# A gated cross-attention and 16-expert block on one core: the opening and the end written anew, all eight chunks written out, and the steps of each chunk placed by tables

## The chip, the core and the metric

The kernel runs on one core of a Trainium2 chip. TensorE (PE) multiplies matrices, VectorE (DVE), ScalarE (ACT) and GpSimd (POOL) do the work between the products, SyncE (SP) issues most of the DMAs. The metric is the device time of one execution in microseconds (us); lower is better.

## The reference, cut to what matters

```python
x = x + tanh(g_xattn[0]) * xattn(layernorm(x), itok, ctx)       # x: 32 x 128 x 128
x = x + tanh(g_ffn[0]) * ffn(layernorm(x), ...)

def xattn(x, layer_idx, weight):                                # one 128x128 matrix for each position
    return einsum('bsd,sod->bso', x, weight[layer_idx])

def ffn(x, router_W, router_b, sW1, sb1, sW2, sb2, eW1, eb1, eW2, eb2):   # 15 experts, one shared
    shared = relu(x @ sW1 + sb1) @ sW2 + sb2
    probs = softmax(x @ router_W + router_b)
    cw = the three largest of probs in each row, the others 0
    ye = einsum('neh,ehd->ned', relu(einsum('nd,edh->neh', x, eW1) + eb1), eW2) + eb2
    return shared + einsum('ned,ne->nd', ye, cw)
```

## The kernel before

The 4096 tokens are worked in eight chunks of 512 (16 positions of 32 rows). For a chunk the kernel normalizes its rows, transposes them (`transpose_xn`), multiplies the rows of each position by that position's matrix (`cross`), adds (`add_cross`), normalizes again (`stats2_of`, the root on POOL, `norm2`), transposes (`transpose_xn2`), and splits the result into a high part (`hi_x2`, ACT) and a low part (`lo_x2`, DVE) in fp32r. The router's product gives logits; DVE picks the three largest probabilities (`shift_logits`, `probabilities`, `top_three`, `gates`). The gates are transposed, stored to DRAM (`write_gates`) and read back spread over all 128 partitions (`spread_gates`), in groups of experts; in chunk 0 the first six are spread by a product with `selector` instead (`spread_directly`).

An expert u takes two times three matmuls of 128x512: `first` gives z from the high and low parts of x and of w1; DVE makes t = max(z, -b1) * gate (`scale`), ACT its high part (`t_hi`), POOL its low part `t_lo` (DVE for the experts in `DVE_LO`), and `second`, five experts later (`LAG`), adds t times w2 into `y_bank`. There are four z banks and eight t slots: `first` of expert u waits for `scale` of u - 4, and a low part waits until its slot was used. `finish_y` adds the offsets that come from the biases; ACT copies y, PE transposes it, DVE adds it to x (`add_y`), SP stores it.

Every engine runs its own list in order. While chunk c's experts run, the steps of the chunks c+1 and c+2 are put between them at the expert numbers of the tables `A_USUAL` and `B_USUAL`; the statistics of the chunks 3 to 7 lie in chunk 0 (`LATE_STATS`). The chunks 1 to 4 run in a loop of two bodies, the others are written out.

The opening, ahead of the first expert: SP and ACT load x of chunk 0 and the 32 position matrices (rows of 512 B), then biases, weights and the rest of x. PE transposes the matrices (L591), ACT and DVE copy them to `ctxT`. Chunk 0's cross product reads `ctxT` by register (L483); for later chunks SP gathers the matrices (L273). The offsets, both normalizations, the router, the choice of gates for chunk 0, and the low parts of w1 (DVE, L1099) and w2 (POOL, L403) all come before the first `first`.

## Time and profile before

| | |
|---|---|
| three runs | 267.07, 265.63, 266.29 us; median 266.29 |
| span of the profiled execution | 264.0 us |
| what lies around the span (median less span) | 2.3 us |
| busy: PE, DVE, ACT, POOL | 237.7, 198.2, 135.6, 150.5 us |
| DMA | 46.14 MB, mean 175 GB/s |

The profile lists no time of its own for the profiled execution beside its span, so sums are made against 264.0 and the 2.3 us are carried along unchanged. Matmuls overlap in the records: a 128x512 one shows 0.39 to 0.40 us, while the next starts 0.23 us after it. The distance between starts is the price, not the duration. PE at work in nine tenths of the span does not say where the other tenth lies; for that the stages are read one by one.

### The profile page before, as it was taken

Reading aid. Unit: us, or ns where it says so; the run is one execution under the profiler, and the core shown is the slowest. Engines: PE = TensorE matmul, PEld = TensorE weight load, DVE = VectorE, ACT = ScalarE, POOL = GpSimd, SP = SyncE. Lnnn points to the kernel's source line nnn. Section 1 sums busy time; section 2 is a strip of 40 time slices with the busy share of each in tenths; the row PEclk is TensorE's granted clock in tenths of the full one; section 3 lists DMA queues with packets and bytes.
Section 4 is the critical chain, followed back from the end, with each engine's and each line's share of the span. In section 5 each row is a group of like instructions: output and inputs, shape, how many; then the busy total and the mean of one; then the engine's idle time right before and its main releaser. Section 6 shows DMA issues by size and latency. Waiting matters only on the chain.

```text
span 264.0 us, 5117 instructions
## 1 busy us (share of the span) xinstructions
PE 237.7 (90%) x1297; PEld 191.5 (73%) x1297; DVE 198.2 (75%) x556; ACT 135.6 (51%) x259; POOL 150.5 (57%) x128
## 2 busy tenths in 40 slices
PE   0886559897999999999999999999999989999992
PEld 0786547665877888788878887888888868887881
DVE  4356885999996988698859976997698868766641
ACT  1454407834565377537752775277537544444430
POOL 5106332656765468546853685369547855675760
PEclk9998555997999999999999999999999999999999
DMA  6999923930993069706960696059406911770101
GB/s 169 240 273 227 212 81 95 322 108 13 344 312 94 12 188 351 258 12 192 363 235 9 175 369 245 8 171 367 176 15 206 357 66 44 260 338 2 41 1 40
DMA packets 32423, 46.14 MB, mean 175 GB/s; under 512 B 3833, under 2 KB 26394, under 8 KB 29458
## 3 DMA queue, kind: packets, MB, share of 16 engines
q1 hardware_dynamic: 32016, 45.77, 55.2%
q10 hardware_dynamic: 386, 0.13, 0.3%
q8 instruction: 8, 0.13, 0.2%
q14 instruction: 13, 0.11, 0.1%
HBM read 36.21 MB, written 2.34 MB: 146 GB/s over the span
## 4 chain that ended last, share of the span: by engine, by line
PE 59%; DVE 14%; POOL 7%; issue 7%; SPq 5%; ACT 4%; DMA 2%; ACTq 0%; DVEq 0%; POOLq 0%
PE y_bank L441 9%; PE z L441 9%; PE y_bank L442 9%; PE y_bank L443 8%; PE z L443 8%; PE z L442 8%; POOL t_lo L426 6%; DVE t_all L989 2%; PE att_bank L470 2%; ACT xn L686 2%; SPq L317 2%; DVE bn L842 2%; DMA x_sb<-in_x 2%; DVE shift L858 1%; PE flip_bank L495 1%
## 5 line engine op out<-in xcount | busy, mean ns | idle before, releaser
L426 POOL TENSOR_TENSOR t_lo<-t_all,t_hi 128x512 fp32r<-128x512 f32 x96 | 125.6, 1316 | 76.4 <-ACT t_hi L755 67.4
L755 ACT ACTIVATE t_hi<-t_all 128x512 fp32r<-128x512 f32 x128 | 79.4, 628 | 91.7 <-DVE t_all L989 81.9
L989 DVE SCALAR_TENSOR_TENSOR t_all<-z,neg_b1T,gates_all 128x512 f32<-128x512 f32 x120 | 87.6, 745 | 26.1 <-PE z L443 22.5
L441 PE MATMUL z<-x_hi,w_hi 128*128 128x512 f32 x128 | 54.9, 429 | 0.0
L441 PE MATMUL y_bank<-t_hi,w_hi 128*128 128x512 f32 x128 | 51.8, 404 | 1.3 <-ACT y_sb L731 1.3
L443 PE MATMUL z<-x_hi,w_lo 128*128 128x512 f32 x128 | 51.5, 402 | 0.0
L442 PE MATMUL y_bank<-t_lo,w_hi 128*128 128x512 f32 x128 | 51.1, 399 | 0.0
L442 PE MATMUL z<-x_lo,w_hi 128*128 128x512 f32 x128 | 51.0, 399 | 0.0
L443 PE MATMUL y_bank<-t_hi,w_lo 128*128 128x512 f32 x128 | 50.8, 397 | 0.0
L998 DVE TENSOR_TENSOR t_lo<-t_all,t_hi 128x512 fp32r<-128x512 f32 x32 | 25.7, 802 | 7.1 <-ACT t_hi L755 6.9
L390 POOL TENSOR_TENSOR rstd<-var_eps,minus_half 128x4 f32<-128x4 f32 x16 | 17.1, 1066 | 24.4 <-DVE var_eps L853 14.5
L441 PEld LDWEIGHTS y_bank<-t_hi,w_hi 128*128 128x128 f32 x128 | 24.1, 188 | 8.7 <-ACT y_sb L731 2.1
L686 ACT ACTIVATE xn<-x_sb,shift,rstd 128x128 f32<-128x128 f32 (+1 forms) x64 | 27.4, 483 | 4.7 <-DVE shift L858 4.7
L443 PEld LDWEIGHTS z<-x_hi,w_lo 128*128 128x128 f32 x128 | 24.6, 192 | 6.1
L441 PEld LDWEIGHTS z<-x_hi,w_hi 128*128 128x128 f32 x128 | 24.7, 193 | 5.6 <-issue 1.0
L443 PEld LDWEIGHTS y_bank<-t_hi,w_lo 128*128 128x128 f32 x128 | 24.3, 190 | 5.9
L442 PEld LDWEIGHTS y_bank<-t_lo,w_hi 128*128 128x128 f32 x128 | 24.4, 190 | 5.5
L442 PEld LDWEIGHTS z<-x_lo,w_hi 128*128 128x128 f32 x128 | 24.8, 194 | 4.2
L591 PE MATMUL z<-ident,gates_all 128*128 128x128 f32 x32 | 7.0, 398 | 7.7 <-DMA gates_all<-in_ctx 7.7
L591 PEld LDWEIGHTS z<-ident,gates_all 128*128 128x128 f32 x32 | 6.0, 212 | 8.3 <-issue 6.6
L961 DVE SCALAR_TENSOR_TENSOR out_sb<-small_bank,scales,x_sb 128x512 f32<-128x512 f32 x8 | 5.9, 741 | 5.1 <-PE small_bank L582 5.0
L511 PE MATMUL small_bank<-router_parts,x_hi 128*128 128x32 f32 x32 | 7.6, 263 | 2.3 <-ACT x_hi L708 1.5
(102 smaller groups left out, 243.1 us busy)
## 6 DMA issues: line engine op xcount, KB each, us to landing
gates_all<-gates_scratch SPq DMA_DIRECT2D x15, 1024.0 KB, 7.3
...
ctx_of_pos<-ctxT SPq DMA_DIRECT2D x112, 64.0 KB, 4.9
...
```

The lines of the kernel that those rows point to most:

```text
L390: pool.tensor_tensor(rstd, veps, minus_half[:, 0:veps.shape[-1]], ALU.pow).then_inc(rsd, 1)
L426: pool.tensor_tensor(t_lo[n][:, :], t[n], t_hi[n][:, :].bitcast(F32), ALU.subtract).then_inc(t_lo_made_pool, 1)
L441: nc.tensor.matmul(ps_out, wh, xh, start=start, stop=False)
L442: nc.tensor.matmul(ps_out, wh, xl, start=False, stop=False)
L443: return nc.tensor.matmul(ps_out, wl, xh, start=False, stop=stop)
L511: nc.tensor.matmul(small_bank[:, i * 2 * NE:(i + 1) * 2 * NE], x2_hi[p][:, sl], router_parts[:, :, :].rearrange("p h e -> p (h e)"), start ...
L591: mm = nc.tensor.transpose(z[m % Z_BANKS][:, i * P:(i + 1) * P], ctx_raw[:, m * TILES + i, :], ident[:, :])
L686: last = nc.scalar.activation(dst[:, i, :], x_sb[:, at, :].rearrange("p a d -> p (a d)"), ACT.Identity, bias=nmr[:, own], scale=rstd[:, own])
L755: nc.scalar.activation(t_hi[n][:, :], t[n], ACT.Copy).then_inc(t_hi_made, 1)
L961: nc.vector.scalar_tensor_tensor(out_sb[p][:, :, :].rearrange("p i d -> p (i d)"), small_bank[:, :], scales[:, 1:2], x_of(c), ALU.mult, AL ...
L989: nc.vector.scalar_tensor_tensor(t[n], z[u % Z_BANKS][:, :], neg_b1T[:, u:u + 1], gates_all[:, u - 1, :], ALU.max, ALU.mult).then_inc(t_re ...
L998: nc.vector.tensor_tensor(t_lo[n][:, :], t[n], t_hi[n][:, :].bitcast(F32), ALU.subtract).then_inc(t_lo_made_dve, 1)
```

## The change

- **Chunks.** All eight are written out. The steps of chunks 1, 2, 3 and 4 that lie in chunks 0 and 1 have tables of their own (`AB_1`, `A_2`, `AB_2`, `A_3`, `LATE_4`); from chunk 2 on `A_USUAL` and `B_USUAL` stand as before, and the statistics of chunk c+3 come in chunk c (`LATE`).
- **Opening.** The matrices are loaded in rows of 4 KB. Chunk 0's x is loaded by ACT alone, chunk 1's between the matrices, chunks 4 to 7 by SP inside chunk 0. The matrices of the chunks 0 and 1 are picked by copies on DVE (8) and ACT (24 of 32) instead of L483 and SP's gather. DVE normalizes the early rows. Chunk 0 is added, normalized, transposed and split in two halves. `keep_awake` puts 30, 14 and 2 transposes of the unit matrix on PE. The first five `first` stand ahead of chunk 0's gates; the offsets lie in the experts 11 to 13 of chunk 0. The low parts of w1 and w2 are made in pieces on POOL and DVE beside the first experts.
- **Each chunk.** t of the shared expert is made by ACT (`shared_t`) instead of DVE, eps is added by POOL instead of DVE, and the offsets enter `y_bank` first instead of last. The gates come in five groups (2, 2, 4, 3, 4 experts); four experts are spread by PE in chunk 0, not six.
- **Low parts on DVE.** Experts 0, 1, 5 in chunk 0; 1, 5, 9, 13 in the chunks 1 to 6 as before; 11, 13, 15 in chunk 7.
- **End.** y of the last chunk is copied, transposed, added and stored in two halves, one on SP's queue and one on ACT's.

```diff
...
+    AB_1 = dict(stats2=1, rsqrt2=2, shift2=4, norm2=3, transpose2=7, hi=6, lo=7, router=8, logits=8, exps=8, choose=9,
+                transpose3=13, copy3=12)
+    A_2 = dict(stats1=3, means1=4, rsqrt1=5, shift1=6, norm1=6, transpose1=10, copy1=9, cross=11, add=12, stats2=13,
+               rsqrt2=15)
...
-    LATE_STATS = {3: 2, 4: 4, 5: 6, 6: 9, 7: 11}
...
-    GROUP = [range(0, 2), range(2, 6), range(6, 10), range(10, E)]
+    GROUP = [range(0, 2), range(2, 4), range(4, 8), range(8, 11), range(11, E)]
...
-    DVE_LO = [1, 5, 9, 13]
...
+    def dve_lo(c):
+        return [0, 1, 5] if c == 0 else [11, 13, 15] if c == LAST else [1, 5, 9, 13]
...
+            gather(2, range(0, 10))
+            write_gates(0)
...
+            spread_gates(0, range(DIRECT + 1, len(GROUP)))
+            gather(2, range(10, POS))
+            for c in range(4, NCHUNK):
+                load_x(sp, c)
...
+            def pick(c, n):
+                return nc.scalar.activation(ctx_of_pos[c][:, n, :],
+                                            ctxT[:, bass.ds(at[c * POS + n - 2 * TILES], 1), :].rearrange("p a o -> p (a o)"),
+                                            ACT.Copy)
...
+            keep_awake(30, y_bank)
+            for m in range(CTX_BANKS):
                 transpose_ctx(m)
...
+            cross_first(0)
+            cross_first(1)
+            keep_awake(14, z[3])
+            transpose_first(0)
...
+            keep_awake(2, z[3])
+            transpose_first(1)
+            first_two()
+            first(0, 2)
+            first(0, 3)
+            cross(1)
+            first(0, 4)
+            transpose_gates(0)
+            spread_directly(0)
+            second(0, 0)
+            spread_directly(1)
...
```

Where the first expert stands on PE, before (z, y and the flip, att and small banks are PSUM; `gates_tok` holds the gates, `selector` spreads them):

```order
L513 MATMUL small_bank<-router_parts,x_lo 128x16
L628 MATMUL z<-ident,off_blocks 80x128
L470 MATMUL att_bank<-ctx_of_pos,xnT 32x128 x16
L525 MATMUL flip_bank<-ident,gates_tok 112x128 x4
L441 MATMUL z<-x_hi,w_hi 128x512
L442 MATMUL z<-x_lo,w_hi 128x512
L443 MATMUL z<-x_hi,w_lo 128x512
L568 MATMUL y_bank<-gatesT_parts,selector 128x512
```

The same place on PE now, from the second half of chunk 0's cross product to the router:

```order
L459 MATMUL small_bank<-ctx_of_pos,xnT 32x128 x8
L645 MATMUL z<-ident 128x128 x14
L486 MATMUL flip_bank<-ident,xn 128x128 x2
L661 MATMUL z<-ident,b1rows 128x16
L662 MATMUL z<-ident,b2rows 128x16
L645 MATMUL z<-ident 128x128 x2
L486 MATMUL y_bank<-ident,xn 128x128 x2
L564 MATMUL z<-x_hi,w_hi 128x512 x2
L517 MATMUL small_bank<-router_parts,x_hi 128x32
L519 MATMUL small_bank<-router_parts,x_lo 128x16
```

The first expert's matmuls (now L564) moved ahead of the router, and the choice of gates moved behind five of them.

ACT's list between the position matrices and the first gates, before:

```order
L779 ACTIVATE ctxT<-z 128x512 x2
L800 ACTIVATE t_all<-flip_bank 128x4x32 x4
L803 ACTIVATE scales<-scales_in 128x2
L785 ACTIVATE w_hi<-gates_all 128x1024 x2
L686 ACTIVATE xn<-x_sb,shift,rstd 128x128 x4
L785 ACTIVATE w_hi<-w_raw 128x1024
L700 ACTIVATE xnT<-flip_bank 128x512
```

And now, the last picks (`ctx_of_pos<-ctxT`, 24 in all, each behind a register instruction) and what is queued behind them:

```order
L855 ISA
L855 ACTIVATE ctx_of_pos<-ctxT 128x128
L762 ACTIVATE exps_sb<-logits 128x60
L816 ACTIVATE t_all<-z,biasT 128x512
L826 ACTIVATE t_hi<-t_all 128x512
L844 ACTIVATE w_hi<-w_raw 128x1024
L777 ACTIVATE gatesT_parts<-small_bank 80x512
L805 ACTIVATE gates_all<-flip_bank 128x512
L781 ACTIVATE gatesT<-small_bank 16x512
L805 ACTIVATE gates_all<-flip_bank 128x512
L839 ACTIVATE w_hi<-gates_all 128x1024
```

The exponentials of chunk 0, the shared expert's t and the first gates stand behind all 24 picks.

DVE at the first experts of chunk 0, before (L989 is `scale`, L842 statistics of a later chunk):

```order
L978 TENSOR_SCALAR t_all<-z,neg_b1T 128x512
L858 SCALAR_TENSOR_TENSOR shift<-mean_var,rstd 128x4
L989 SCALAR_TENSOR_TENSOR t_all<-z,neg_b1T,gates_all 128x512 x2
L998 TENSOR_TENSOR t_lo<-t_all,t_hi 128x512
L842 BN_STATS bn<-x_sb 128x6 x4
L889 TENSOR_TENSOR x_lo<-flip_bank,x_hi 128x512
```

And now (L1114 is `scale`, L1123 a low part of t, L1129 of w1, L1135 of w2):

```order
L1087 TENSOR_TENSOR gates_tok<-gates_tok 128x4x15
L1001 SCALAR_TENSOR_TENSOR x_sb<-att_bank,scales,x_sb 128x512
L1123 TENSOR_TENSOR t_lo<-t_all,t_hi 128x512
L1135 TENSOR_TENSOR w_lo<-w_raw,w_hi 128x512
L1114 SCALAR_TENSOR_TENSOR t_all<-z,neg_b1T,gates_all 128x512
L1129 TENSOR_TENSOR w_lo<-gates_all,w_hi 128x512
L1008 BN_STATS bn<-x_sb 128x6 x2
L1114 SCALAR_TENSOR_TENSOR t_all<-z,neg_b1T,gates_all 128x512
L1123 TENSOR_TENSOR t_lo<-t_all,t_hi 128x512
```

Low parts of the weights moved in between the first `scale`s, and the first `scale` stands behind the whole choice of gates.

## Rows read from the trace of the kernel before

**Rows 1.** Stages: busy us (instructions) of each engine, PEclk, DMA share, GB/s
```profile
0.00:39.59 39.59, 23.20 (x155) 20.93 (x156) 24.40 (x87) 14.48 (x29) 13.04 (x20) 0.81 0.86 200
39.59:71.60 32.01, 28.69 (x142) 21.74 (x140) 28.34 (x112) 18.55 (x38) 18.00 (x16) 0.86 0.53 170
71.60:98.94 27.34, 27.02 (x155) 21.34 (x153) 23.23 (x61) 15.67 (x31) 16.64 (x14) 1.00 0.51 160
98.94:125.43 26.49, 26.49 (x154) 21.36 (x153) 21.60 (x57) 15.57 (x32) 16.99 (x14) 1.00 0.62 204
230.79:258.33 27.54, 27.16 (x118) 21.37 (x116) 15.32 (x22) 11.23 (x18) 17.72 (x14) 1.00 0.24 94
258.33:264.00 5.67, 0.66 (x4) 0.42 (x4) 0.75 (x1) 0.60 (x1) 0.00 (x0) 0.98 0.19 46
```
**Rows 2.** Timeline of PE in chunk 2: start, length, instruction
```profile
104.74 0.40 PE L443 MATMUL y_bank<-t_hi,w_lo 128*128 128x512 f32 x1
104.97 0.18 PE L511 MATMUL small_bank<-router_parts,x_hi 128*128 128x32 f32 x1
...
105.78 0.66 PE L453 MATMUL flip_bank<-ident,xn 128*128 128x128 f32 x4
106.19 0.47 PE L441 MATMUL z<-x_hi,w_hi 128*128 128x512 f32 x1
...
107.98 1.08 PE L470 MATMUL att_bank<-ctx_of_pos,xnT 128*32 128x128 f32 x32
```
**Rows 3.** The chain that ended last, in the opening: start, length, engine and line
```profile
13.97 4.27 DMA x_sb<-in_x
...
21.92 0.76 DVE x_sb L876
...
22.70 0.89 DVE bn L882 x4
...
24.34 1.02 POOL rstd L390
...
25.39 2.31 DVE shift L858
...
27.72 1.66 ACT xn L686 x4
...
32.27 2.35 DVE var_eps L853
```
**Rows 4.** Timeline of POOL beside that chain
```profile
25.32 2.35 POOL L403 TENSOR_TENSOR w_lo<-w_raw,w_hi 128x1024 fp32r<-128x1024 f32 x1
```
**Rows 5.** DMA in two stretches (columns as in rows 1)
```profile
12.00:14.00 2.00, 2.00 (x11) 2.00 (x10) 0.87 (x2) 1.41 (x4) 0.00 (x0) 1.00 0.96 271
...
48.00:50.00 2.00, 1.31 (x10) 1.29 (x11) 1.97 (x8) 1.75 (x5) 1.15 (x2) 1.00 1.09 411
```
**Rows 6.** Timeline of ACT in the opening: four pieces of 128x128 each
```profile
11.29 1.64 ACT L686 ACTIVATE xn<-x_sb,shift,rstd 128x128 f32<-128x128 f32 x4
...
15.46 0.78 ACT L800 ACTIVATE t_all<-flip_bank 128x128 f32<-128x128 f32 x4
```
**Rows 7.** ACT's register instructions at L686 in the loop: ns min/median/max
```profile
L686 ACTq FUSED_REGOPS  x18: 43/74/83, 76.0 to 156.2; - x18
```
**Rows 8.** DVE's low parts of t: ns min/median/max
```profile
L998 DVE TENSOR_TENSOR t_lo<-t_all,t_hi x32: 673/692/1371, 46.3 to 253.2; 128x512 fp32r<-128x512 f32 x32
```
**Rows 9.** Timeline of the end: SP's four stores
```profile
260.48 1.72 SPq L310 DMA_DIRECT2D out_dram<-out_sb  x4
```
**Rows 10.** Timeline of SP: the gathers of chunks 1 and 2
```profile
20.96 19.02 SPq L273 DMA_DIRECT2D ctx_of_pos<-ctxT  x26
```
**Rows 11.** The page's DMA issues: KB each, median us from issue to landing
```profile
gates_all<-gates_scratch SPq DMA_DIRECT2D x15, 1024.0 KB, 7.3
```
**Rows 12.** Stretches of low granted clock (columns as in rows 1)
```profile
26.00:44.00 18.00, 12.29 (x69) 9.73 (x69) 14.24 (x55) 6.49 (x14) 6.03 (x4) 0.50 0.57 133
...
62.00:66.00 4.00, 4.00 (x12) 3.11 (x11) 3.86 (x16) 2.67 (x5) 2.29 (x2) 0.57 0.10 21
```

More of the change, by code:

```diff
@@ L280, in write_gates @@
[L280 to L297 removed]
+                sp.wait_ge(gatesT_copied, c + 1)
@@ L339, in beside @@
-            def beside(c, left=NCHUNK):
-                if left > 3:
-                    at = matrices_of(after(after(after(c))))
-                    gather(after(after(after(c))), at, range(0, POS // 2))
-                if c[1] > 0:
-                    store(before(c))
-                if left > 1:
-                    write_gates(after(c))
-                    spread_gates(after(c), range(0, len(GROUP) - 1))
-                if left > 3:
-                    gather(after(after(after(c))), at, range(POS // 2, POS))
-                if left > 1:
-                    spread_gates(after(c), range(len(GROUP) - 1, len(GROUP)))
@@ L354, in _ @@
[L354 to L363 removed]
+            sp.dma_start(w2_raw[:, 0, :], sW2).then_inc(w2_loaded[0], 16)
+            sp.dma_start(w2_raw[:, 1:8, :], eW2[0:7].rearrange("e h d -> h e d")).then_inc(w2_loaded[0], 16)
@@ new lines, in _ @@
+            for n in range(len(W2_LO_POOL)):
+                lo_w2(n)
+            for n in range(4, len(W1_LO_POOL)):
+                lo_w1(n)
+            for c in range(NCHUNK):
+                for u in range(NE):
+                    for f, at_step in plan(c):
+                        if at_step.get("rsqrt1") == u:
+                            rsqrt1(f)
+                        if at_step.get("rsqrt2") == u:
+                            rsqrt2(f)
+                    if not on_dve(c, u):
+                        low(c, u)
@@ L529, in first @@
             def first(c, u):
[L531 to L540 removed]
+                p = c % 2
@@ L658, in experts @@
-                    if u == Y_TRANSPOSE and c[1] > 0:
-                        transpose_y(before(c), after(c) if left > 1 else c)
-            experts((0, 0), plan((0, 0)))
-            with pe.Fori(0, LOOPS) as k:
-                for r in (1, 2):
-                    experts((k, r), plan((k, r)))
-            for n, c in enumerate(TAIL):
-                experts(c, plan(c, len(TAIL) - n), len(TAIL) - n)
+                        if at_step.get("transpose3") == u:
+                            transpose_gates(f)
@@ new lines, in _ @@
+            copy_ctx(0)
+            copy_ctx(2)
+            copy_xnT(0)
+            copy_ctx(4)
+            copy_ctx(6)
+            act.wait_ge(ctx_copied_act, CTX_BANKS // 2)
+            act.wait_ge(ctx_copied_dve, CTX_BANKS // 2)
+            for i in range(TILES):
+                for q in (2, 3):
+                    last = pick(0, TILES * q + i)
+                last.then_inc(picked_act, 1)
+            hi_w1(0, 4)
+            copy_xnT(1)
+            for n in range(0, 6):
+                pick(1, n)
@@ new lines, in _ @@
+            hi_first(0)
+            hi_w1(4, 8)
+            hi_first(1)
+            for n in range(6, POS):
+                last = pick(1, n)
+            last.then_inc(picked_second, 1)
+            exps(0)
+            shared_t(0)
+            hi_t(0, 0)
+            hi_w2(0, 8)
+            copy_gates(0)
+            copy_spread(1)
+            hi_w1(8, 16)
+            for c in range(NCHUNK):
+                for u in range(NE):
+                    if c > 0 and u == 0:
+                        shared_t(c)
+                    if c > 0 or u > 0:
+                        hi_t(c, u)
+                    if c == 0 and u in (1, 2):
+                        copy_spread(u + 1)
+                    if c == 0 and u == 1:
+                        hi_w2(8, 16)
+                    for f, at in plan(c):
@@ L828, in _ @@
-            with act.Fori(0, LOOPS) as k:
-                for r in (1, 2):
-                    experts((k, r), plan((k, r)))
-            for n, c in enumerate(TAIL):
-                experts(c, plan(c, len(TAIL) - n))
-            copy_y(c)
+                    if u == Y_COPY and c > 0:
+                        copy_y(c - 1)
+            act.wait_ge(y_added, (LAST + 1) * NE)
+            act.wait_ge(y_transposed, LAST)
+            for half in range(2):
+                own = slice(half * HALF, half * HALF + HALF)
+                nc.scalar.activation(y_sb[:, own], y_bank[:, own], ACT.Copy).then_inc(y_copied, 1)
@@ L1139, in _ @@
-            shifts1(2)
-            experts((0, 0), plan((0, 0)))
-            with dve.Fori(0, LOOPS) as k:
-                for r in (1, 2):
-                    experts((k, r), plan((k, r)))
-            for n, c in enumerate(TAIL):
-                experts(c, plan(c, len(TAIL) - n))
-            add_y(c)
+            shift_logits(0)
+            dve.wait_ge(biases_copied, 2)
+            probabilities(0)
+            top_three(0)
+            gates(0)
+            add_cross(1)
+            low(0, 0)
```

1290 lines of the change are left out of this document (693 added, 597 removed).

## The prediction, made before the changed kernel ran

> **What bounds the kernel now.** I read the stages first [rows 1], cut at the first `first` of a chunk. From 98.94 us on PE has work in every microsecond: chunk 2 takes 26.49 us, PE is busy in all of them, and the chunks 3, 4 and 5 repeat it. So the middle of the kernel is TensorE's own work, and nothing that only moves steps between the other engines can shorten it. The price of that work is read from the distance of starts [rows 2]: 0.23 us for a 128x512 matmul (104.74 to 104.97), 0.81 for a router (104.97 to 105.78), 0.41 for four transposes (105.78 to 106.19), 1.08 for a cross product. The 96 expert matmuls of a chunk are 22.1 us of the 26.49.
>
> What is left to gain lies at both ends. The first expert starts at 39.59 us, and PE's 23.2 busy us until then are transposes and small products, at a granted clock of 0.50 from 26 to 44 us [rows 12]. Chunk 0 takes 32.01 us although it holds only 11 of the 16 `second`, and DVE is busy in 28.34 of them: there DVE is the bound. Chunk 1 is nearly normal (27.34). The end, 5.67 us after the last expert matmul, is copies, transposes, an add and stores in a row. Last I read the chain that ended last [rows 3], to see what makes the opening long: chunk 1's x lands at 18.24 (13.97 plus 4.27), DVE works on it before it adds chunk 0's cross product at 21.92, one small DVE instruction takes 2.31 us while POOL makes a low part of w2 in 2.35 us [rows 4] (started 0.07 us apart, ended together), another takes 2.35, and then come logits and gates before PE starts an expert.
>
> **The change, part by part.** The sum goes by six stages, against the span of 264.0 us; 2.3 us around the span are added at the end.
>
> *Opening, 39.6 to 22.0 us.* Chunk 0's cross product now needs the matrices in `ctxT` and the picks. Matrices and x of two chunks are 2.5 MB. In the old opening the DMA moved 271 GB/s, with 411 GB/s at its best later [rows 5]; counted from 2 us, so the data are there at 8.3 to 11.5 us, and with the last transposes and copies behind them `ctxT` is whole at about 14.5. A pick is a 128x128 copy with a register instruction ahead of it: between 0.20 us (a quarter of 0.78) and 0.41 (a quarter of 1.64) [rows 6] plus 0.07 [rows 7]; I take 0.35, nearer the copies' row with the register work doubled. ACT's first eight cost 2.8 us, so the second half of the cross product ends at about 17.8. From there two ways lead to the first expert. On DVE and POOL: half an add (0.4), half the statistics with their means (0.7), eps and the root on POOL (1.2, of which 1.02 is measured), normalization (0.4), transpose and high part (0.8) [rows 3]: 3.5, and up to 1.0 more because the two halves' roots stand in line on POOL: 22. On ACT: a copy (0.6), six more picks (2.1), two halves of the high part and 512 columns of w1 (1.2): 21.7. The two meet, and I take 22.0. With picks of 0.27 and 0.48 the eight plus six before it make 20.9 and 23.8; with late loads 26. What is removed against the old chain is the wait for chunk 1's x, the two blocked DVE instructions (4.7), ACT's 1.66, and all of logits and gates, which now lie behind the first matmul.
>
> The `keep_awake` transposes run while PE would wait for loads and picks; if the 30 run at 0.2 us each they end at 8 us, before the matrices can be transposed in full, so I count them at nothing; without that cover each further microsecond of them is a microsecond of opening.
>
> The Trainium skill (DMA: Bandwidth & Descriptors, Specifications) says that transfers of 512 B or more already run at line rate. By that rule 4 KB rows bring nothing over the old rows of 512 B, so the data would be there at the late end, 11.5 instead of the middle, 9.9, and the sum would be 1.6 longer: 251.2. The two stretches of rows 5 differ more than that rule allows, though not in row length alone.
>
> *Chunk 0, 32.0 to 34.0 us.* DVE stays the bound. From its 28.34 us I take the statistics of three of the five late chunks (1.3 each: 0.89 and the means [rows 3]), two low parts of t (0.69 each [rows 8]) and the shared expert's t (0.7): 6.0 less. I add the choice of chunk 0's gates (about 4.2 of the 5.0 us between 34.62 and 39.59), four low parts of weights of 128x512 (2.8), and chunk 1's add and statistics (2.0): 9.0 more. That is 31.3 us of DVE. At the old share (28.34 of 32.01) it would take 35.4; since eps moved to POOL and with it the kind of instruction that stood blocked for 2.35 us, I take 34.0. The lower bound is PE: 27 thirds of experts at 0.69, two routers, two cross products, four transposes of four, four spreads, fifteen offset columns: 18.6 + 1.6 + 2.2 + 1.6 + 0.9 + 1.7, about 27. The upper one is 38, with 15 small DVE waits of a quarter microsecond for the direct gates that ACT copies behind its picks.
>
> *Chunk 1, 27.3 as before.* PE's work grows by one offset matmul (0.23); DVE loses late statistics. *Chunks 2 to 6, 131.9 as before* (98.94 to 230.79): PE works without a gap, t of the shared expert on ACT (0.6 of some 11 idle us a chunk) and eps on POOL (under 0.3 of 9.5 idle) are hidden by that; if POOL or ACT lost that room, the price is a PE wait of their excess. The low parts 1, 5, 9, 13 stay where they were. *Chunk 7, 27.5 to 27.2:* y is copied one expert earlier, so the 0.38 us in which PE stands (27.54 less 27.16 [rows 1]) go. The three low parts on DVE (11, 13, 15) cost nothing, DVE is busy in 15.3 of 27.5.
>
> *End, 5.7 to 4.9.* Half an add and half a transpose leave the path (0.6), and the four stores of 1.72 us [rows 9] are split over two queues, which lets the first half run beside the second; one more instruction in each step gives 0.3 back. Bounds 4.4 and 5.7.
>
> Sum: 22.0 + 34.0 + 27.3 + 131.9 + 27.2 + 4.9 = 247.3, with 2.3 around it 249.6 us, 16.7 under the median of 266.29.
>
> **The rivals.**
> (a) *PE becomes the bound in chunk 0.* If DVE's waits vanish with the blocked instructions, chunk 0 takes 28: 243.6. For it speaks that the five `first` ahead of the gates give DVE a start; against it DVE's 31 us.
> (b) *SP is late with chunk 1's gates.* Behind the gates of chunk 0, SP's list now holds 6 gathers, the 16 loads of chunks 4 to 7 and 8 gathers before `write_gates(1)`. A gather costs 0.73 (19.02 by 26 [rows 10]), a load at least 0.43 (as a store) and at most 0.73: 17 to 22 us. Begun at about 34, that ends at 51 to 56, when chunk 1 begins, and a megabyte of gates takes 7.3 to land [rows 11]. The four z banks and the `second` of chunk 0 still to do cover about 5: up to 4 us of wait, 253.6.
> (c) *DVE and POOL block one another.* Seven DVE instructions of chunk 0 (three low parts of t, four of weights) read two SBUF tensors while POOL makes low parts. The row says that this is rare: 0.69 in the median and 1.37 once at worst [rows 8]. If each were held as that one was, 0.68 more, chunk 0 grows by 4.8: 254.4. The Trainium skill (SBUF: State Buffer, Who interferes with whom) states it as a rule: a DVE instruction with two SBUF inputs contends with a GpSimd instruction that reads SBUF, and the later one blocks fully; by the median here it seldom does.
> (d) *The clock.* PE stands for some 2 us twice between first expert and gates; if the granted clock falls to half there as it did at 62 to 66 us after an idle stretch [rows 12], 6 us of PE work at 0.43 instead of 0.23 cost up to 3: 252.6.
> (e) *The work is only moved.* Gates, weights and offsets pile up behind the first matmul and chunk 0 takes 44: 259.6. DVE's 31 us speak against it.
> (f) *Slower than before: the picks.* All 24 picks of ACT stand ahead of chunk 0's exponentials, the shared t and the gates. If one costs 1.1 us instead of 0.35, 24 of them cost 18 more and the kernel takes 267.6; from about 1.05 each the change loses. The dearest row near it is 0.41 plus 0.07, and even SP's gather through DMA costs 0.73 to issue.
>
> **How the numbers follow.** My forecast, 249.6 (246 to 253 by its own bounds, opening and chunk 0 partly making up for one another): 0.61. (a) 0.12, (b) 0.08, (c) 0.05, (d) 0.06, (e) 0.05, (f) 0.03. The range 243.0 to 257.0 holds all but (e), (f) and a small part of (a). A difference of 0.5%, 1.3 us, is about what a measurement of this kernel can tell from no change. Faster by more: all but (f) and a little, 0.95; within it 0.02; slower 0.03.
>
> **What would show it.** In the new profile: the first expert matmul at 21 to 24 us; ACT's picks under 0.5 us from start to start; chunk 0 at 33 to 36 us with DVE busy in nine tenths of it; chunk 1 within 1 us of 27.3; the chunks 2 to 5 at 26.4 to 26.6 with PE busy throughout; under 5.2 us after the last expert matmul. The prediction is wrong if the chunks from 2 on have gaps on PE, or if the opening stays above 28 us.

## The result and the profile after

The changed kernel takes 263.67 us in the median of eight runs (262.7 to 265.6), the kernel before 266.2 in runs beside them: a ratio of 0.9905, 95% interval 0.9879 to 0.9931. That is 1% faster, where 249.6 us (6% faster) was forecast, and outside the range of 243 to 257. The traces of e1, c4 and c5 come from executions over 1.5% longer than the shortest of the same kernel; the ratios leave such executions out.

The stages of the kernel after, in the order of [rows 1]: opening, the chunks 0 to 3, chunk 6, chunk 7, end.

```profile
core 0: us, PE busy (x) PEld busy (x) DVE busy (x) ACT busy (x) POOL busy (x), PEclk, DMA share, GB/s
0.00:25.41 25.41, 18.33 (x125) 16.47 (x125) 13.21 (x58) 9.53 (x27) 7.33 (x23) 0.87 0.76 218
25.41:69.04 43.63, 34.22 (x213) 25.79 (x213) 33.02 (x107) 23.74 (x50) 23.32 (x25) 0.92 0.43 131
69.04:97.57 28.53, 26.88 (x156) 21.59 (x157) 22.67 (x73) 16.02 (x32) 17.81 (x17) 1.00 0.55 183
97.57:125.36 27.79, 26.41 (x154) 21.37 (x153) 21.53 (x65) 17.33 (x35) 18.47 (x18) 1.00 0.69 229
125.36:151.59 26.23, 26.23 (x155) 21.42 (x154) 21.05 (x65) 16.11 (x31) 18.20 (x17) 1.00 0.61 203
204.04:228.90 24.86, 24.86 (x118) 20.20 (x117) 19.61 (x47) 13.12 (x23) 17.03 (x14) 1.00 0.51 185
228.90:256.30 27.40, 26.93 (x119) 21.35 (x117) 14.04 (x20) 12.54 (x21) 18.97 (x15) 1.00 0.25 97
256.30:260.90 4.60, 0.49 (x4) 0.20 (x2) 0.88 (x2) 0.00 (x0) 0.00 (x0) 0.84 0.23 57
```

The opening gave 14.2 us (39.59 to 25.41) and chunk 0 took 11.6 of them back (32.01 to 43.63). Chunks 1 and 2 took 2.5 more; the chunks 3 to 7 and the end gave 3.0. Read chunk 0's row closely: no engine is busy in more than 34.2 of its 43.6 us, and PE's clock is below 1. So no engine's amount of work fills the stage. PE's own list there and behind it shows where it stands (the last column is the wait ahead of an instruction and who ended it; "issue" where the view names nobody):

```profile
start us, us, engine line op out<-in xcount [idle before <-releaser]
37.92 0.76 PE L555 MATMUL z<-x_hi,w_hi 128*128 128x512 f32 x1 [2.01 <-DVE t_all L1114]
38.49 0.63 PE L556 MATMUL z<-x_lo,w_hi 128*128 128x512 f32 x1
38.91 0.63 PE L557 MATMUL z<-x_hi,w_lo 128*128 128x512 f32 x1
...
44.45 0.63 PE L496 MATMUL flip_bank<-ident,xn 128*128 128x128 f32 x4 [1.31 <-ACT xn L734]
...
49.10 0.25 PE L517 MATMUL small_bank<-router_parts,x_hi 128*128 128x32 f32 x1 [2.63 <-issue]
...
68.94 0.31 PE L638 MATMUL small_bank<-ident,off_blocks 128*80 128x128 f32 x1 [1.95 <-DVE off_blocks L1147]
...
79.24 0.50 PE L605 MATMUL y_bank<-gatesT_parts,off_rows 80*128 80x512 f32 x1 [1.65 <-ACT y_sb L798]
...
107.89 1.08 PE L477 MATMUL att_bank<-ctx_of_pos,xnT 128*32 128x128 f32 x32 [1.38 <-issue]
```

All PE waits of chunk 0 together are 9.4 us (43.63 less 34.22). Behind the first of them the distance of starts is 0.42 us (38.49 to 38.91), not the 0.23 of [rows 2]: the clock is at its lower level (columns of the next rows as in the first view, PEclk third from the end).

```profile
38.00:40.00 2.00, 2.00 (x5) 1.61 (x6) 1.97 (x9) 0.47 (x1) 0.47 (x3) 0.50 1.02 414
40.00:42.00 2.00, 1.86 (x6) 1.13 (x5) 2.00 (x7) 1.12 (x2) 2.00 (x2) 0.76 1.03 352
50.00:52.00 2.00, 2.00 (x9) 1.66 (x9) 1.73 (x5) 0.53 (x2) 1.81 (x2) 0.80 0.45 105
52.00:54.00 2.00, 2.00 (x6) 1.52 (x6) 1.89 (x7) 0.82 (x2) 0.69 (x1) 0.50 0.52 114
54.00:56.00 2.00, 2.00 (x14) 1.67 (x13) 1.26 (x14) 0.94 (x2) 0.59 (x1) 0.85 0.30 86
```

Time by what the clock lacked of 1 makes 1.0, 0.5, 0.4, 1.0 and 0.3: 3.2 us. What is left, 34.2 less 3.2, is 31 us of PE work. Who holds PE up is seen in DVE's list, here beside three POOL instructions (the last one stands for two low parts):

```profile
36.04 0.69 DVE L1129 TENSOR_TENSOR w_lo<-gates_all,w_hi 128x512 fp32r<-128x512 f32 x1 [1.36 <-ACT w_hi L839]
...
37.04 0.73 DVE L1114 SCALAR_TENSOR_TENSOR t_all<-z,neg_b1T,gates_all 128x512 f32<-128x512 f32 x1
...
41.95 0.15 DVE L1020 SCALAR_TENSOR_TENSOR shift<-mean_var,rstd 128x4 f32<-128x4 f32 x1
...
46.52 1.22 DVE L942 SCALAR_TENSOR_TENSOR shift<-mean_var,rstd 128x4 f32<-128x4 f32 x1 [0.33 <-POOL rstd L362]
47.66 0.74 DVE L1114 SCALAR_TENSOR_TENSOR t_all<-z,neg_b1T,gates_all 128x512 f32<-128x512 f32 x1
48.32 0.68 DVE L1027 TENSOR_TENSOR x_lo<-flip_bank,x_hi 128x512 fp32r<-128x512 f32 x1
...
67.33 1.27 DVE L1144 CAST off_blocks<-off_whole_T 128x16 fp32r<-128x16 f32 x1
```

```profile
45.17 1.31 POOL L362 TENSOR_TENSOR rstd<-var_eps,minus_half 128x4 f32<-128x4 f32 x1
46.46 1.26 POOL L398 TENSOR_TENSOR t_lo<-t_all,t_hi 128x512 fp32r<-128x512 f32 x1
...
66.05 2.51 POOL L398 TENSOR_TENSOR t_lo<-t_all,t_hi 128x512 fp32r<-128x512 f32 x2 [3.81 <-ACT t_hi L826]
```

At 36.04 DVE stands for a weight's high part from ACT, with the `scale` that PE needs two places behind it. At 46.52 chunk 2's `shift1_of`, needed by nobody yet, waits for POOL's root and is then held until POOL's low part ends (1.22 us; the like instruction at 41.95 took 0.15), with chunk 1's `x_lo` behind it, for which the router waits. At 67.33 a cast of the offsets ends with POOL's low part too (its twin behind it takes 0.16 us), ahead of PE's wait of 1.95 us.

Five small DVE instructions of chunk 0 end like this, within 0.1 us of the end of a low part of t on POOL: this shift, one each of logits and gates (0.98 and 1.19 us where the same lines take 0.22 and 0.21 elsewhere) and two casts. Together they take 4.9 us more than the like instructions that were not held.

### The profile page after: what moved, and what is told of

Its sections match the earlier page's. It is cut to its first block, busy times and chain, and to the rows that moved or that the text cites. A ratio compares the mean times of both kernels' runs of the same rounds, so it can differ in the third digit from the quotient of the medians.

```text
span 260.9 us, 4773 instructions
## 1 busy us (share of the span) xinstructions
PE 236.8 (91%) x1339; PEld 191.2 (73%) x1339; DVE 187.3 (72%) x552; ACT 139.9 (54%) x277; POOL 156.3 (60%) x153
## 4 chain that ended last, share of the span: by engine, by line
PE 63%; issue 10%; POOL 10%; DVE 9%; ACT 4%; DMA 2%; ACTq 1%; DVEq 0%; POOLq 0%
POOL t_lo L398 9%; PE z L555 8%; PE y_bank L584 8%; PE y_bank L582 8%; PE y_bank L583 8%; PE z L557 8%; PE z L556 8%; DVE t_all L1114 2%; PE att_bank L477 2%; DMA x_sb<-in_x 2%; DVE bn L930 1%; PE flip_bank L448 1%; PE z L645 1%; PE z L434 1%; PE small_bank L631 1%
## 5 line engine op out<-in xcount | busy, mean ns | idle before, releaser
L398 POOL TENSOR_TENSOR t_lo<-t_all,t_hi 128x512 fp32r<-128x512 f32 x98 | 127.2, 1310 | 67.9 <-ACT t_hi L826 66.0
L1114 DVE SCALAR_TENSOR_TENSOR t_all<-z,neg_b1T,gates_all 128x512 f32<-128x512 f32 x120 | 88.0, 742 | 38.3 <-PE z L557 34.6
L555 PE MATMUL z<-x_hi,w_hi 128*128 128x512 f32 x126 | 53.5, 424 | 2.4 <-DVE t_all L1114 2.4
L557 PE MATMUL z<-x_hi,w_lo 128*128 128x512 f32 x126 | 50.0, 397 | 0.0
L556 PE MATMUL z<-x_lo,w_hi 128*128 128x512 f32 x126 | 49.6, 394 | 0.0
L557 PEld LDWEIGHTS z<-x_hi,w_lo 128*128 128x128 f32 x126 | 23.9, 190 | 5.5
L1123 DVE TENSOR_TENSOR t_lo<-t_all,t_hi 128x512 fp32r<-128x512 f32 x30 | 23.2, 775 | 3.9 <-ACT t_hi L826 3.9
L734 ACT ACTIVATE xn<-x_sb,shift,rstd 128x128 f32<-128x128 f32 x28 | 12.2, 483 | 3.0 <-DVE shift L1020 2.7
L722 ACT ACTIVATE xn<-x_sb,shift,rstd 128x128 f32<-128x128 f32 x24 | 10.4, 483 | 3.4 <-DVE shift L942 3.4
L930 DVE BATCH_NORM_STATS2 bn<-x_sb 128x6 f32<-128x128 f32 x32 | 6.9, 278 | 5.6 <-DMA x_sb<-in_x 5.6
L362 POOL TENSOR_TENSOR rstd<-var_eps,minus_half 128x4 f32<-128x4 f32 x8 | 9.3, 1163 | 0.7
L477 PE MATMUL att_bank<-ctx_of_pos,xnT 128*32 128x128 f32 x224 | 7.6, 275 | 1.4 <-issue 1.4
```

Of the source, the lines that this page charges most:

```text
L398: pool.tensor_tensor(t_lo[n][:, :], t[n], t_hi[n][:, :].bitcast(F32), ALU.subtract).then_inc(t_lo_made_pool, 1)
L477: mm = nc.tensor.matmul(att_bank[32 * q:32 * q + 32, i * D:(i + 1) * D], xnT[:, i, 32 * q:32 * q + 32], ctx_of_pos[c % 2][:, TILES * q + i ...
L555: nc.tensor.matmul(zu, w1_hi[:, u, :], x2_hi[p][:, :], start=True, stop=False)
L556: nc.tensor.matmul(zu, w1_hi[:, u, :], x2_lo[p][:, :], start=False, stop=False)
L557: nc.tensor.matmul(zu, w1_lo[:, u, :], x2_hi[p][:, :], start=False, stop=True).then_inc(z_done, 1)
L734: last = nc.scalar.activation(xn2[:, i, :], x_sb[:, c * TILES + i, :], ACT.Identity, bias=shift2[:, i:i + 1], scale=rstd2[:, i:i + 1])
```

## The experiments

Every kernel but the c-series is the changed kernel with the one change that its name and its lines below give. Theory A: steps of chunk 0 (in e4, of the chunks 1 and 2) stand in the wrong place of lists that are worked in order. B: DVE's amount of work is the bound. C: the clock. The ratio is to the kernel before, run beside them (after: 0.9905, chunk 0 at 43.63). The last column is of one execution each and moves with the clock: where PE's list of chunk 0 is unaltered it lies between 42.0 (e6) and 46.8 (e10). From chunk 3 to chunk 6 all traces agree to 0.03 us a chunk.

| | ratio, 95% interval | first expert, chunk 0 in the trace |
|---|---|---|
| e1 shift later | 0.9802 (0.9764 to 0.9840) | 25.95, 46.03 |
| e2 w1 later | 0.9886 (0.9842 to 0.9930) | 25.63, 43.58 |
| e3 offsets later | 0.9869 (0.9830 to 0.9909) | 26.40, 41.43 |
| e4 chunks 1 and 2 | 0.9822 (0.9786 to 0.9858) | 25.18, 46.64 |
| e5 PE kept busy | 0.9830 (0.9772 to 0.9888) | 23.79, 42.05 |
| e6 more DVE work | 0.9930 (0.9893 to 0.9967) | 25.71, 42.02 |
| e7 Tanh late | 0.9879 (0.9836 to 0.9922) | 23.38, 43.62 |
| e8 low parts on POOL | 0.9920 (0.9887 to 0.9954) | 24.79, 46.52 |
| e9 rows of 512 B | 0.9999 (0.9959 to 1.0039) | 26.69, 46.68 |
| e10 no keep_awake | 1.0045 (1.0014 to 1.0076) | 26.10, 46.84 |
| c1 four orders | 0.9767 (0.9730 to 0.9804) | 26.26, 38.98 |
| c2 and the opening | 0.9654 (0.9625 to 0.9683) | 24.39, 40.67 |
| c3 more orders | 0.9641 (0.9602 to 0.9679) | 23.79, 39.36 |
| c4 c3 kept busy | 0.9625 (0.9595 to 0.9655) | 24.02, 44.01 |
| c5 last order | 0.9731 (0.9680 to 0.9783) | 23.14, 42.04 |

**Four orders, one at a time.**

```diff
e1, A_2:   -shift1=6, norm1=6     +shift1=7, norm1=7
e2, DVE:   -if c == 0 and u == 1: +if c == 0 and u == 2:
                lo_w1(0)
```

> One table entry: chunk 2's shift and first normalization in chunk 0 at expert 7 instead of 6, so that they stand behind chunk 1's low part of x in DVE's list. Theory A (chunk 0 is long because steps stand in the wrong place of lists that are worked in order): PE's wait of 2.63 us before chunk 1's router shrinks to under 1 us and the half-clock stretch behind it (7 matmuls at 0.43 instead of 0.23 us, 1.4 us) goes; chunk 0 takes 40.0 to 42.0 us instead of 43.6, the kernel 260 to 262.5 instead of 263.7. Theory B (DVE's amount of work is the bound of chunk 0): the same work in another order, chunk 0 stays within 0.4 us of 43.6, the kernel at 263.7.

> DVE's low part of w1 in chunk 0 one expert later, behind the third scale instead of ahead of it, so that the scale does not wait with it for ACT's high part. Theory A: PE's wait of 2.01 us at 36 to 38 us shrinks to about 0.3, its half-clock stretch (1.4 us) goes, and the normalization of chunk 1 comes over 1 us earlier; chunk 0 takes 40.0 to 42.0 us, the kernel 260 to 262.5. If the time won is only waited for at the next step (the direct gates, chunk 1's transposes or router), chunk 0 stays above 43. Theory B: no change, 43.6 and 263.7.

e1 is 1.0% below the changed kernel's ratio (2.7 us): its router no longer waits. In its trace the clock spoils it: half-clock stretches stand under the first experts (26 to 33 us) and, in place of after's two, in one long piece behind the wait of 2 us that stayed.

```profile
38.00:42.00 4.00, 1.93 (x7) 1.33 (x8) 2.64 (x7) 3.83 (x6) 1.93 (x2) 1.00 0.44 129
42.00:50.00 8.00, 6.76 (x19) 4.18 (x19) 6.79 (x23) 5.04 (x10) 6.70 (x8) 0.55 1.01 350
50.00:58.00 8.00, 8.00 (x29) 6.67 (x28) 4.99 (x17) 3.68 (x8) 4.89 (x4) 0.59 0.51 134
```

e2 moved its wait without gaining: the 2.01 us shrank to 0.12, but 1.56 came up one expert later (the low part, itself 1.22 us long, now stood ahead of the next scale) and 1.18 after that. Its own clause for that case held, chunk 0 stayed at 43.58. Taken alone this could be read as theory B.

```diff
e3, PE:    -if c == 0 and u == NE - 1: +if c == 1 and u == 1:
                transpose_offsets()
   DVE:    -if c == 1 and u == 1:      +if c == 1 and u == 2:
                copy_offsets()
e4, A_3:   -norm1=3               +norm1=4
   SP:     -gather(c + 3, range(0, POS // 2))
           +gather(c + 3, range(0, POS if c == 1 else POS // 2))
           (and no second half of it for c == 1)
```

> The transposition of the offsets in chunk 1 after expert 1 instead of at the end of chunk 0, and their copy one expert later. Theory A: PE's wait of 1.95 us at 67 to 69 us goes, since the experts of chunk 1 run meanwhile: 261.5 to 262.2 for the kernel. Rival: chunk 1's first expert waits for its low part of x at that place anyway, or chunk 1's offset product waits for the copy: the time stays at 263.7 and the wait is found up to 5 us later. Theory B: no change.

> Two edits for the chunks 1 and 2: ACT normalizes chunk 3 one expert later, behind the copy of y instead of ahead of it, and SP issues all 16 gathers of chunk 4 ahead of the store of chunk 0, not half of them behind chunk 2's gates. Theory A: PE's wait of 1.65 us at 79 us and its wait of 1.38 us at 107.9 us both go, chunk 1 takes 26.8 to 27.3 us instead of 28.5, chunk 2 26.3 to 26.5 instead of 27.8, the kernel 260.5 to 261.2. Rival: the gathers delay the store of chunk 0 and chunk 2's gates behind it, and chunk 1 or 2 waits for gates instead: no gain. Chunk 0 is as before, 43.6, in all theories.

e3's wait of 1.95 us is gone from chunk 0 (41.43), a wait of 1.59 ahead of chunk 2's transposes stands in chunk 1 instead, and 0.4% is not separable from nothing: its rival. e4 took away both waits it aimed at (chunk 2 at 26.33 us) for 0.8%, 2.2 us. So what the view called "issue" at 107.89 was SP's gather of chunk 4, whose second half stood behind chunk 2's gates.

**Is it DVE's work?**

```diff
e6, DVE:   +if c == 0 and u in (10, 12, 13, 14):
           +    nc.vector.tensor_copy(out_sb[0][:, :, :], x_sb[:, 0:TILES, :])
e8:        -[1, 5, 9, 13]         +[13]       (experts whose low part DVE makes, chunks 1 to 6)
```

> Four more DVE copies of 128x512 (about 0.7 us each, 2.7 us together) in chunk 0, behind the scales of the experts 10, 12, 13 and 14; the result does not use them. Theory B (DVE's amount of work bounds chunk 0): 2.5 to 3 us more, 266.2 to 266.7. Theory A (order and waits; DVE is idle for 10.6 of chunk 0's 43.6 us): under 0.8 us more, 263.7 to 264.5.

> In the chunks 1 to 6 DVE makes the low part of expert 13 only, POOL those of 1, 5 and 9 too (18 low parts move from 0.69 us on DVE to 1.27 us on POOL). If PE's own work is the bound there, the chunks 3 to 5 stay at 26.23 us and the kernel at 263.7. Rival: POOL's 15 low parts (19.1 us) and its roots make the second products of a chunk wait, 0.3 us and more a chunk, 265.5 or above. Other rival: fewer DVE instructions that read SBUF twice beside POOL mean fewer held ones, chunks 1 and 2 get up to 1 us shorter each.

The four copies took 2.4 us together (0.42 to 1.14); the kernel is 0.25% (0.7 us) slower than after. The intervals don't separate that from nothing, nor from 1.9 us, but they do from the 2.4 us (0.9%) of B. B falls for the part of chunk 0 in which the copies stand, behind the experts 10 to 14, where DVE waited for PE before (1.10 and 1.83 us); for the first half no run added DVE work. In e8's chunks 3 to 5 nothing changes (26.23 us each), the ratio differs by 0.15% from after: PE is the bound there, and which engine makes these low parts decides nothing. Its chunks 1 and 2 took 27.96 and 27.42 us in the trace, 0.6 and 0.4 less than in after, which would fit its rival of fewer held DVE instructions; the ratio doesn't show it.

**The clock.**

```diff
e5, PE:    +keep_awake(30, y_bank)       ahead of transpose_xn(0)
           +keep_awake(18, small_bank)   ahead of first(0, 6)
           +keep_awake(22, small_bank)   ahead of router(1)
e10, PE:   -keep_awake(30, y_bank), -keep_awake(14, z[3]), -keep_awake(2, z[3])
```

> The changed kernel with transposes of the unit matrix put on PE in three of its waits and nothing else altered: 30 behind the first four banks of matrices (wait of 3.5 us before chunk 0's rows), 18 before the seventh first product (2.0 us), 22 before chunk 1's router (2.6 us). Theory C (a good part of the loss is the granted clock, which falls behind idle stretches; chunk 0 showed 2.8 us of it, the four other traces 3 to 10 us): the waits stay, but no stretch at 0.50 follows them; chunk 0 takes 39.5 to 41.5 us in place of 43.6, the opening 24 to 25 instead of 25.4, the kernel 259.5 to 262 instead of 263.7, and its executions scatter less. Theory A alone (the waits themselves are the loss): no change, or up to 1 us more where the transposes overrun a wait. Theory B (amount of DVE work): no change.

> The changed kernel without its 46 transposes of the unit matrix. If they keep the clock up as they are meant to, the clock stands at 0.50 in more of the opening and of chunk 0's first experts, and the kernel takes 1 to 4 us more: 264.7 to 267.5. If they only fill time (PE's 14 and 2 of them took 3.25 and 0.44 us between the cross product and the first expert), the first expert starts at 25 to 25.4 as now and the time stays at 263.7. Rival: the 14 overrun the wait they stand in, so that without them the opening is 0.7 us shorter: 263.

> The changed kernel once more, unaltered, for a second trace. If the half-clock stretches are tied to the waits, they stand in the same places as in the first (38 to 41 and 51 to 54 us) and chunk 0 takes 43.4 to 43.9 us. If a fall comes at one of several waits by chance, the waits are the same to 0.1 us but the stretches stand elsewhere (in the opening or in the first experts, say) and chunk 0 takes anything from 42 to 46.6 us, as in the traces of kernels that left the place unaltered.

First the stages of e5, then a stretch of e10:

```profile
0.00:23.79 23.79, 18.82 (x154) 16.34 (x154) 13.19 (x58) 9.50 (x27) 7.05 (x23) 1.00 0.82 231
23.79:65.84 42.05, 35.84 (x252) 28.03 (x253) 31.17 (x107) 23.89 (x50) 23.75 (x25) 1.00 0.44 139
65.84:95.92 30.08, 28.42 (x155) 22.80 (x156) 22.79 (x73) 16.00 (x32) 17.75 (x17) 0.94 0.56 189
```

```profile
24.00:28.00 4.00, 3.28 (x13) 2.29 (x12) 1.56 (x6) 3.24 (x13) 3.02 (x5) 0.50 0.39 111
28.00:32.00 4.00, 4.00 (x12) 3.32 (x13) 2.37 (x18) 2.13 (x5) 0.00 (x0) 0.50 0.21 59
```

In e5 the clock stands at 1.00 through opening and chunk 0; both get 1.6 us shorter with the waits of DVE and ACT still there. Of the 3.2 us that the clock lacked in chunk 0 half came back, the rest is now waited for. A fall comes in chunk 1 (0.94, 30.08 us), behind a wait of 1.66. The ratio is 0.75% under after's, the intervals just overlap, and the scatter did not shrink (260.1 to 265.5), against what was expected. Without any such transposes (e10) the kernel is 1.4% (3.7 us) slower than after, and slower than before: 24 to 32 us run at half clock, from the end of the opening into chunk 0's first experts.

The second trace of the unaltered kernel (262.62 us in that run) has the three largest waits of chunk 0 to 0.01 us, chunk 0 at 43.60, and stretches in the same two places, the first one longer. That is no rule, though. In e6, alike up to 54 us, the wait of 2.65 us ahead of the router is followed by no stretch (1.00 from 48 to 56 us); chunk 0 takes 42.0, and chunk 1 30.1 with a fall of its own. And in e4, e8 and e9, which leave PE's list up to chunk 0 as it is, the stretch that after has at 20 to 24 us, under fourteen idle transposes, stands between 26 and 32 us under the first experts, and chunk 0 takes 46.5 to 46.7. Such an execution is 3 us longer in chunk 0; what decides between them was not settled.

The clock goes with the time: of after's eight runs the two longest (265.0 and 265.6 us) are the two with the lowest granted clock over the whole execution, 0.952, and the shortest has the highest, 0.971. In the ten runs of e10 that its ratio is from it is 0.95 in the median, in after's eight 0.965; that its 3.7 us are clock rests on this and on one trace, whose stretch e4, e8 and e9 have too. That the same kernel runs a different number of matmuls at half clock from execution to execution is also what the Trainium skill has (TensorE: Matmul & The Clock Gate, Part 1).

**The opening.**

```diff
e7, ACT:   Tanh of the scales moved from ahead of copy_ctx(0) to behind copy_ctx(6)
    PE:    transpose_xn(0), (1) after banks 5, 7 instead of 3, 5
e9, SP:    -rows.rearrange("(p j) d -> p (j d)", j=ROWS)   +rows.rearrange("(j p) d -> p j d", j=ROWS)
           (copies of the banks contiguous to match)
```

> In the opening, ACT's Tanh of the two scales (whose load lands at 10.9 us, behind all matrices) stands behind its copies of the matrices instead of ahead of them, and PE transposes chunk 0's rows behind six banks instead of four. Theory A: ACT's first copy comes at about 9 instead of 12.6 us, the matrices are whole at 15.5 to 16.5 instead of 18.1, the first expert starts at 23 to 24 instead of 25.4, and the kernel takes 261 to 262.5. Rival: DVE (statistics ahead of its four copies) or the last load of matrices sets the end instead, and the opening is at most 0.5 us shorter: 263.2 to 263.7.

> The position matrices loaded in rows of 512 B (natural order) instead of 4 KB, with the copies of the banks contiguous to match. By the skill's rule (512 B already run at line rate) the last matrices land at 10.4 us as now, give or take 0.3, and the time stays within 0.5 us of 263.7. Rival (each row has a price of its own): the last matrices land 1 us or more later, x with them, and the first expert starts at 26 us or later.

ACT's list of after, then of e7:

```profile
10.89 0.20 ACT L848 ACTIVATE scales<-scales_in 128x2 f32<-128x2 f32 x1 [6.37 <-DMA scales_in<-in_g_ffn]
12.62 1.09 ACT L834 ACTIVATE ctxT<-z 128x512 f32<-128x512 f32 x2 [1.53 <-issue]
...
18.33 1.71 ACT L855 ACTIVATE ctx_of_pos<-ctxT 128x128 f32 x8 [0.93 <-DVE ctxT L959]
```

```profile
8.09 0.60 ACT L834 ACTIVATE ctxT<-z 128x512 f32<-128x512 f32 x1 [1.90 <-PE z L434]
...
14.69 0.20 ACT L863 ACTIVATE scales<-scales_in 128x2 f32<-128x2 f32 x1
16.32 1.31 ACT L853 ACTIVATE ctx_of_pos<-ctxT 128x128 f32 x6 [1.44 <-DVE ctxT L959]
```

In after, ACT waits 6.4 us for the two scales, which SP's queue brings behind all matrices. In e7 the first copy comes 4.5 us earlier, the picks 2.0, the first expert 2.0 (23.38); now DVE's copies end last, as half of the rival said. Of these 2 us only 0.26% of the kernel's time show, less than the intervals tell apart; c2 below, with the same edit and eighteen more idle transposes on top of c1, is 1.1% under c1. In e9 the matrix loads are issued later and take longer (two lines of the view of L285, after, then e9: time of an issue, first and last issue; then issue to landing):

```profile
L285 SPq DMA_DIRECT2D gates_all<-in_ctx x4: 413/428/436, 0.7 to 4.1; - x4
...
DMA to landing us min/median/max: 3.4/5.4/6.5
```

```profile
L285 SPq DMA_DIRECT2D gates_all<-in_ctx x4: 433/517/1086, 0.7 to 6.3; - x4
...
DMA to landing us min/median/max: 4.1/6.2/7.8
```

The last matrices land at 12.4 instead of 10.4 us, the first expert starts 1.3 us later, and the kernel is as slow as the one before. Part of that is the clock stretch in chunk 0 named above: three of its runs are 266.2 to 266.9, one 264.2, and after's shortest is 262.7. If those two are both free of the stretch, the rows cost 1.5 us, about what the opening shows. The transfer itself is slower: the DMA engines are busy throughout in both traces, but move less (last two columns; after, then e9).

```profile
4.00:6.00 2.00, 2.00 (x11) 2.00 (x10) 0.00 (x0) 0.52 (x1) 0.00 (x0) 1.00 1.00 371
6.00:8.00 2.00, 2.00 (x17) 2.00 (x16) 0.00 (x0) 0.00 (x0) 0.00 (x0) 1.00 1.08 339
```

```profile
4.00:6.00 2.00, 2.00 (x19) 2.00 (x18) 0.00 (x0) 0.39 (x1) 0.00 (x0) 1.00 1.10 273
6.00:8.00 2.00, 1.60 (x16) 1.37 (x14) 0.00 (x0) 0.00 (x0) 0.00 (x0) 1.00 1.16 280
```

The first two loads are issued at 0.7 and 1.2 us in both and land 0.7 and 1.7 us later in e9. The last is issued 2.2 us later on top of that; whether the slow transfers hold up the issue, this run doesn't tell.

**Together.** c1 is e1 to e4 in one; c2 adds e7 and 18 idle transposes ahead of the sixth bank; c3 to c5 go on:

```diff
c3:  -lo_w1(0) at u == 2   +lo_w1(0) at u == 4;   AB_2: transpose2=4, hi=3, lo=4
c4:  c3 +keep_awake(8, small_bank) ahead of and behind first(0, 7)
c5:  c3, lo_w1(0) at u == 5;   AB_1: -shift2=4 +shift2=3
```

> The four reorderings together: chunk 2's first normalization, the low part of w1, the transposition of the offsets, and in chunks 1 and 2 the copy of y and the gathers. PE's waits that they aim at are 2.0, 2.6, 1.95, 1.65 and 1.4 us, 9.6 together. Theory A with clock: each edit alone gave less than its wait because the next wait in chunk 0, or a half-clock stretch behind a wait that stayed, took its place; together they leave fewer waits to fall behind, chunk 0 takes 38.5 to 40.5 us, the kernel 256.5 to 259.5. Rival: their single gains only add up (0 to 1.9 us each, 3.4 in all): 260.3. Second rival: the time is taken by chunk 0's offset products, gates and low parts on PE's path whatever the order, and chunk 0 stays above 42: 261 or more.

> c1_orders with ACT's Tanh behind its copies of the matrices, chunk 0's rows transposed behind six banks, and 18 transposes of the unit matrix in PE's wait of 2.2 us before the sixth bank. If the opening's fall of the clock comes from that wait, PE keeps 1.0 from 4 us to the first expert and on to 30 us, the first expert starts at 22.5 to 23.5 us and the kernel takes 254 to 257.5, with less scatter. Rival: the fall comes behind another wait (1.1 us before the cross product, 0.5 before the first expert) and only moves: first expert at 23.4 to 25, the kernel within 1.5 us of c1_orders.

> c2_orders_opening with DVE's low part of w1 behind the scale of expert 4 instead of 2, and chunk 2's second transposition in chunk 1 one expert later. The low part took 1.22 us ahead of the scale that PE's wait of 1.57 us ended on; the second one aims at a wait of 1.58 us in chunk 1. Theory A: both waits shrink to 0.5 us or less and the half-clock stretch of chunk 0 (42 to 51 us, some 4 us lost) comes less or not: 253 to 255.5. Rival (the low part is needed as soon): SP's spreading of the groups that wait for it lands later, and PE waits for gates of expert 8 instead: 257 or more.

> c3_orders_more with 16 transposes of the unit matrix on PE in chunk 0, ahead of and behind the eighth first product, where PE waited 1.57 and 1.18 us in c2_orders_opening. If the clock fell there because PE stood, chunk 0 has no stretch at 0.50 and takes 36.5 to 38 us, the kernel 252 to 254, with a scatter under 1.5 us. Rival: with the waits gone in c3 the transposes only add their 1.6 us: c3's time plus 0.5 to 1.6.

> c3_orders_more with chunk 1's shift on DVE at expert 3 instead of 4, ahead of the low part of w1, which comes at expert 5. In c3's trace PE waits 3.0 us for chunk 1's normalized rows: the shift (1.24 us, held beside POOL) stands behind the low part, although its root was done 1.7 us before. Theory A: that wait shrinks by 2 us or more, chunk 0 takes 36 to 38 us instead of 39.4, the kernel 254 to 256. Rival: the wait moves to the router behind it (its low part of x), the kernel stays at 257.

c1: 0.9767, 1.4% (3.7 us) under after. Its trace has chunk 0 at 38.98 and chunk 2 at 26.37, as theory A had them, but it is one of the shortest executions (258.6 against a median of 259.7); the four ratios alone would add up to 2.4%. That would fit edits that overlap, a wait taken away being partly waited for at the next one; the intervals, added up, don't separate the two sums. c2: 0.9654, 257.3 us, 2.5% below after. Its opening keeps the clock at 1.00, chunk 0 does not:

```profile
0.00:24.39 24.39, 18.14 (x143) 15.27 (x143) 13.12 (x58) 9.61 (x27) 7.05 (x23) 1.00 0.78 225
24.39:65.06 40.67, 35.86 (x211) 26.95 (x212) 29.97 (x102) 23.35 (x49) 21.36 (x22) 0.87 0.41 134
```

0.13 of 40.67 is up to 5.3 us of clock, and 4.8 us (40.67 less 35.86) are waits. c3 and c4 miss their expected 253 to 255.5 and 252 to 254: 0.9641 and 0.9625 are not separable from c2. In c3 the wait only moved (3.0 us ahead of chunk 1's transposes). c5 is worse than all three: the low part of w1 at expert 5 holds back SP, which waits for it before it spreads chunk 0's last gates and goes on to loads, gathers and chunk 1's gates; so DVE, and then PE, stand in chunk 1 (DVE's list, then PE's):

```profile
72.56 0.75 DVE L1116 SCALAR_TENSOR_TENSOR t_all<-z,neg_b1T,gates_all 128x512 f32<-128x512 f32 x1 [2.25 <-DMA gates_all<-gates_scratch]
```

```profile
75.08 0.79 PE L605 MATMUL y_bank<-gatesT_parts,off_rows 80*128 80x512 f32 x1 [2.73 <-DVE off_rows L1154]
```

c2, c3 and c4 beat both kernels; c2, the least of them, the changed one by 2.5% and the one before by 3.5%.

## Why the prediction missed, by its own steps

The forecast was 14.1 us short: opening 3.4, chunk 0 9.6, chunk 1 1.2, around the span 0.5; the chunks 2 to 6 together came out 0.6 lower, chunk 7 0.2 higher, the end 0.3 lower. (The traced execution took 262.7 us, 1.8 of them around its span, and the median lies 1.0 above it; the 0.5 holds both.)

- **Chunk 0, "DVE stays the bound", 34.0.** The step that failed: the stage took 43.63. DVE's busy time looks well counted (31.3 forecast, 33.02 measured), but partly by luck: 4.9 of the 33.0 are the held instructions, so the work itself is about 28. And DVE is busy in 76% of the stage, not nine tenths; in e6 2.4 us more of its work cost 0.7 by the medians. The prediction scaled one engine's busy time; the stage is set by who stands behind whom on four lists (9.4 us of waits, two of the three longest behind a held DVE instruction), by PE's 31 us where 27 were counted, and by 3.2 us of clock. Of PE's 4 us too few 1.4 are offsets; most of the rest, by estimate, are matmuls of 128x512 that stand first behind another kind (0.30 to 0.34 us to the next start, some 13 times) or last before a wait (0.39 to 0.40, 7 times). Even its own upper bound of 38 counted only small waits for gates.
- **Offsets, 1.7 us.** Mis-sized: each column is two instructions, 30 starts 0.10 us apart, 3.1 us (the line of L631: "x30: 164/250/250").
- **Opening, 22.0.** The picks are cheap (0.21 us on ACT, 0.15 on DVE, for the 0.35 taken), so rival (f) fell. The matrices were whole at 18.1 us, not 14.5: what the sum left out was Tanh ahead of ACT's copies, waiting for a load at the back of SP's queue; taking that away gave 2.0 us of the 3.4 (e7).
- **`keep_awake` counted at nothing.** The 30 did not overrun, they end at 7.6 us. The 14 did: at half clock they took 3.25 us (1.75 in e4), so chunk 0's first rows, ready at 22.9 us, were transposed from 23.6, and 0.3 us of that reached the first expert. Still, leaving out all 46 costs 3.7 us (e10): the cover had a price of its own, as far as the clocks show by clock.
- **4 KB rows.** The forecast's middle value against the rule of the Trainium skill (DMA: Bandwidth & Descriptors, Specifications), that rows of 512 B already run at line rate. e9 goes against the rule: with such rows the loads move 273 to 280 GB/s instead of 339 to 371 (4 to 8 us), and the last of the same 2 MB lands 2.0 us later.
- **Chunk 1 as before, chunks 2 to 6 without a gap.** Two waits were missed, 1.65 and 1.38 us, both order (e4). The chunks 3 to 5 are 26.23, 0.26 under before; chunk 6 lost a wait of 0.88. So the small error of the chunks 2 to 6 is luck: chunk 2 is 1.3 longer than before, the others together 1.8 shorter.
- **Rivals.** (e), the work only moved, chunk 0 at 44 and 259.6, had 0.05 and is what happened in size, with an opening later than it assumed. It was put aside with DVE's 31 us, the very argument that failed. (d) the clock occurred, at its full price of 3, behind the waits that end at 38 and 49 us. (b) did not occur in the changed kernel: SP was through with its list at 59.4 us, later than the 51 to 56 of its sum, but the gates were copied only at 64.8 and written at once. c5 shows the like with its price. (c) occurred at its size, 4.9 us of DVE time for its 4.8, on other instructions than it named: the seven large low parts took 0.86 at most, but small ones were held, among them the shift of 128x4 (1.22 us in chunk 0, 1.25 and 1.27 in chunk 1, instead of 0.15), as the Trainium skill (SBUF: State Buffer, Who interferes with whom) has it of a DVE instruction with two SBUF inputs. (a) did not occur.

What is shown: order is a cause, by e1 and e4, whose intervals lie clear of after's, and by c1; the idle transposes are worth their price by e10, and that the price is clock is likely. What is open: the shortest chunk 0 of any trace is still 38.98 us, and what keeps it 5 us above 34.0 was not taken apart; nor did a run take the holding of DVE by POOL out of chunk 0 by itself.
